# A vision tower on one core: the combine of one group and the attention of the next as one stage, and the first expert's first tiles cut by image

## What was changed

Combine and the next group's attention become one function on each engine (`comb_attention`), in which their steps alternate; the first group's attention and the last group's combine keep their old order. To make room in SBUF and PSUM, the transposed weights have one copy in the merged stage (`cT_hi[0]`, where there were two), the result of the combine is put into a buffer of its own (`fin`, no longer over `hres`), and the combine's products and its final transposes share bank 7. The first two images' logits are kept in the later images' part of `cexp`, so several waits of the dispatch are dropped or moved. The first three hidden tiles of the first expert are each computed for three images (384 columns) inside the last dispatch steps and for the fourth image (128 columns) when its slots are there; before, each was one product of 512 columns after them. The diff is cut to its core.

```diff
+        pT_hi, pT_lo, prob, fin = phase(
+            ("pT_hi", [P, R, NQ], f32r), ("pT_lo", [P, R, NQ], f32r), ("prob", [P, 2, R, NT], f32),
+            ("fin", [P, 2, R, D], f32))
...
-        _, cT_hi0, cT_hi1, cT_lo1, oT, fcls, _, cT_lo0 = phase(
-            ("next_x", [P, 2, R * D + 2 * C * NT], f32),
-            ("cT_hi0", [P, E, NT], f32r), ("cT_hi1", [P, E, NT], f32r), ("cT_lo1", [P, E, NT], f32r),
-            ("oT", [P, 2, C, NT], f32), ("fcls", [G, D], f32), ("gap", [P, 696], f32), ("cT_lo0", [P, E, NT], f32r))
+        _, cT_hi0, _, cT_lo0 = phase(
+            ("next_x", [P, 2, R * D + 2 * C * NT], f32), ("cT_hi0", [P, E, NT], f32r),
+            ("next_g", [P, 6112], f32), ("cT_lo0", [P, E, NT], f32r))
+        cT_hi1, _, cT_lo1 = phase(
+            ("cT_hi1", [P, E, NT], f32r), ("hi_gap", [P, 3088], f32), ("cT_lo1", [P, E, NT], f32r))
...
+        def cT_bank(b, k, attn):
+            return bank(5 + k % 2) if attn and b >= 1 else bank(k)
...
+        def outT_bank(c, attn):
+            return bank(7) if attn else bank(4 + c)
+
+        def fin_bank(attn):
+            return bank(7) if attn else bank(6)
...
+        def logits_sb(b):
+            return cexp[:, b + 2, :, :] if b < 2 else lsb[:, b - 2, :, :]
...
+            def hidden_three(g, j):
+
+                if j % 2 == 0:
+                    pe.wait_ge(w1_split, g * E * (J // 2) + j // 2 + 3)
+                k, jj = j // 2, slice(j % 2 * P, (j % 2 + 1) * P)
+                for c in range(C):
+                    s = slice(c * W, c * W + W - P)
+                    mm3(bank(j)[:, 0:W - P], w1_hi[:, k, c, jj], w1_lo[:, k, c, jj],
+                        slot_hi[:, 0, s], slot_lo[:, 0, s], c == 0, False, shared=True)
+
+            def hidden_fourth(g, j):
+
+                k, jj = j // 2, slice(j % 2 * P, (j % 2 + 1) * P)
+                for c in range(C):
+                    s = slice(c * W + W - P, (c + 1) * W)
+                    m = mm3(bank(j)[:, W - P:W], w1_hi[:, k, c, jj], w1_lo[:, k, c, jj],
+                            slot_hi[:, 0, s], slot_lo[:, 0, s], False, c == C - 1, shared=True)
+                m.then_inc(hidden_ready, 1)
...
+            def comb_out(g, b, c, attn):
+                n, k = g * G + b, 0 if attn else b % 2
+                if c == 0:
+                    pe.wait_ge(cT_split, (n + 1) * E // 2)
+                if c == 0 and b == 0:
+                    pe.wait_ge(ccls_copied, g + 1)
                     pe.wait_ge(eo_split, (g + 1) * E - 1)
-                if b == 1:
-                    pe.wait_ge(ccls_copied, g * 2 + 2)
-                if b >= 1:
+                if c == 0 and b == 1 and not attn:
+                    pe.wait_ge(ccls_copied, g + 2)
+                if not attn and b >= 1:
                     pe.wait_ge(outT_copied, n * C)
-                for c in range(C):
-                    for e in range(E):
-                        if b == 0 and c == 0 and e == E - 1:
-                            pe.wait_ge(eo_split, (g + 1) * E)
-                        o = b * D + c * P
-                        m = mm3(bank(4 + c)[:, 0:NT], slot_hi[:, e, o:o + P], slot_lo[:, e, o:o + P],
-                                cT_hi[b % 2][:, e, :], cT_lo[b % 2][:, e, :], e == 0, e == E - 1)
-                    m.then_inc(outT_ready, 1)
-
-            def comb_fin(g, b):
+                if attn and c == 1:
+                    pe.wait_ge(outT_copied, n * C + 1)
+                if attn and c == 0 and b >= 1:
+                    pe.wait_ge(fin_done, n)
+                for e in range(E):
+                    if b == 0 and c == 0 and e == E - 1:
+                        pe.wait_ge(eo_split, (g + 1) * E)
+                    o = b * D + c * P
+                    m = mm3(outT_bank(c, attn)[:, 0:NT], slot_hi[:, e, o:o + P], slot_lo[:, e, o:o + P],
+                            cT_hi[k][:, e, :], cT_lo[k][:, e, :], e == 0, e == E - 1)
+                m.then_inc(outT_ready, 1)
+
...
+            def comb_attention(g, prev):
+
+                attn_xT(g, 0, prev)
+                attn_xT(g, 1, prev)
+                comb_out(prev, 0, 0, True)
+                attn_g(g, 0, True)
+                comb_out(prev, 0, 1, True)
+                attn_scores(g, 0)
+                comb_cT(prev, 1, 0, True)
+                comb_cT(prev, 1, 1, True)
+                attn_v(g, 0)
+                comb_cT(prev, 1, 2, True)
+                comb_cT(prev, 1, 3, True)
+                attn_g(g, 1, True)
+                comb_fin(prev, 0, True)
+                attn_pT(g, 0, True)
+                comb_out(prev, 1, 0, True)
+                attn_xT(g, 2, prev)
+                attn_scores(g, 1)
+                attn_out(g, 0, True)
+                attn_v(g, 1)
+                comb_out(prev, 1, 1, True)
+                attn_pT(g, 1, True)
+                attn_g(g, 2, True)
+                comb_fin(prev, 1, True)
+                comb_cT(prev, 2, 0, True)
+                comb_cT(prev, 2, 1, True)
+                attn_xT(g, 3, prev)
+                attn_scores(g, 2)
+                comb_cT(prev, 2, 2, True)
+                comb_cT(prev, 2, 3, True)
+                attn_out(g, 1, True)
+                attn_v(g, 2)
+                attn_pT(g, 2, True)
+                attn_g(g, 3, True)
+                comb_out(prev, 2, 0, True)
+                attn_scores(g, 3)
+                attn_v(g, 3)
+                comb_out(prev, 2, 1, True)
+                comb_cT(prev, 3, 0, True)
+                comb_cT(prev, 3, 1, True)
+                comb_fin(prev, 2, True)
+                attn_out(g, 2, True)
+                disp_yT(g, 0)
+                attn_pT(g, 3, True)
+                comb_cT(prev, 3, 2, True)
+                comb_cT(prev, 3, 3, True)
+                disp_logits(g, 0)
+                comb_out(prev, 3, 0, True)
+                disp_logits(g, 1)
+                comb_out(prev, 3, 1, True)
+                disp_lT(g, 0)
+                comb_fcls(prev, True)
+                disp_yT(g, 1)
+                comb_fin(prev, 3, True)
+                attn_out(g, 3, True)
+                disp_logits(g, 2)
+                pe.wait_ge(fcls_done, g)
+
...
+                    if i == IT - 2:
+                        pe.wait_ge(slots_split, (g * IT + IT - 3) * C)
+                        pe.wait_ge(lsb_ready, (g + 1) * IT * R)
+                        hidden_three(g, 0)
+                        hidden_three(g, 1)
                     disp_slots(g, i)
...
 
+                pe.wait_ge(dT_exp, (g + 1) * IT * 2)
+                hidden_three(g, 2)
                 pe.wait_ge(slots_split, (g * IT + IT - 1) * C)
-                pe.wait_ge(dT_exp, (g + 1) * IT * 2)
-                hidden(g, 0, 0)
-                hidden(g, 0, 1)
+                for j in range(AHEAD):
+                    hidden_fourth(g, j)
                 disp_slots(g, IT - 1)
-                for j in range(2, AHEAD):
...
+                    if i == IT - 4:
+                        act.wait_ge(yT_ready, (g + 1) * G)
+                        act.wait_ge(lT_ready, (g * IT + IT - 2) * 2)
+                        act.wait_ge(cexp_ready, (g * G + G - 2) * R + 1)
+                        round_w1(g, 0, 0)
+                        round_w1(g, 0, 1)
...
+            def comb_attention(g, prev):
+
+                link = Link(attn_link, g * A_LINKS)
+                late = Link(disp_link, SETUP_LINKS + g * L_LINKS)
+                attn_front(g, 0, True)
+                expert_lo(prev, E - 1)
+                attn_front(g, 1, True)
+                edge_stats_last(prev)
+                tokens_var(g, 1)
+                tokens_cls()
+                comb_rinv(prev)
+                attn_g(g, 0)
+                tokens_rstd(g, 1)
+                attn_xhat(g, 2, link)
+                attn_mask(g, 0, link)
+                comb_cT(prev, 1, 0, True)
+                comb_cT(prev, 1, 1, True)
+                attn_v(g, 0)
+                comb_cT(prev, 1, 2, True)
+                comb_cT(prev, 1, 3, True)
+                attn_g(g, 1)
+                attn_rinv(g, 0, link)
+                attn_pT(g, 0, True)
+                comb_fin(prev, 0, True)
+                attn_xhat(g, 3, link)
+                attn_front(g, 2, True)
+                attn_mask(g, 1, link)
+                attn_res(g, 0, link, prev)
+                attn_v(g, 1)
+                attn_stats(g, 0, link)
+                attn_rinv(g, 1, link)
+                attn_pT(g, 1, True)
+                attn_g(g, 2)
+                comb_fin(prev, 1, True)
+                comb_cT(prev, 2, 0, True)
+                comb_cT(prev, 2, 1, True)
+                attn_front(g, 3, True)
+                attn_mask(g, 2, link)
+                comb_cT(prev, 2, 2, True)
+                comb_cT(prev, 2, 3, True)
+                attn_res(g, 1, link, prev)
+                attn_v(g, 2)
+                attn_rinv(g, 2, link)
+                attn_pT(g, 2, True)
+                attn_g(g, 3)
```

(191 more changed lines are left out.)

398 lines of the change are left out of this document (233 added, 165 removed).

## What the kernel has to compute

```python
h = edge_map(x)                                   # gray, 3x3 filters, absolute values, sum
h = concatenate([cls_tok, h], axis=1)             # [16, 257, 256]
n = layernorm(h)
scores = (n @ WQ.T) @ (n @ WK.T).T * 256 ** -0.5  # causal, and zeros masked too
h = h + softmax(masked) @ (n @ WV.T)
xn = rmsnorm(layernorm(h), norm_gamma)
logits = einsum('bnd,esd->bnes', xn, rmsnorm(slot_embeds))
dispatch = softmax(logits, axis=1)                # over the tokens
combine = softmax(logits.reshape(b, n, e * s))    # over the 1024 slots
slots = einsum('bnd,bnes->besd', xn, dispatch)
eo = gelu(slots @ w1 + b1) @ w2 + b2              # per expert, hidden width 1024
out = h + einsum('bmd,bnm->bnd', eo, combine)
```

## Baseline

| | before |
|---|---|
| median of 3 runs | 1435.8 us |
| profiled execution, its own time | 1432.4 us |
| span of its profile | 1430.5 us |
| mean granted TensorE clock | 0.975 |
| TensorE busy | 1309.8 us (92%) |
| VectorE busy | 1005.5 us (70%) |
| ScalarE busy | 829.2 us (58%) |
| TensorE's share of the chain that ended last | 71% |

### Profiler output for the unedited kernel

The page is one execution under the profiler, slowest core; times in us unless marked ns, Lnnn a source line. Parts: engine busy times, 40 slices in busy tenths (PEclk is TensorE's granted clock), DMA queues, the critical chain, the costliest instruction groups (busy, mean ns, idle before and its releaser), DMA issues.

```text
span 1430.5 us, 24620 instructions
## 1 busy us (share of the span) xinstructions
PE 1309.8 (92%) x8205; PEld 1155.5 (81%) x8205; DVE 1005.5 (70%) x1919; ACT 829.2 (58%) x1659; POOL 392.9 (27%) x315
## 2 busy tenths in 40 slices
PE   5877979999998889999999798999999788999998
PEld 4766768898897668888898676888889676888888
DVE  6777968768747886778767796777785797444433
ACT  3145866556535776556545677566553587655542
POOL 0002125444202114445301213344410211544420
PEclk9989999999999999999999999999999999999999
DMA  4000024343200013434200003434400001333310
GB/s 156 23 1 1 1 64 147 106 128 113 60 30 1 1 30 125 127 112 135 88 8 24 1 1 107 132 110 120 129 22 31 1 1 45 111 95 99 96 41 30
DMA packets 90385, 94.81 MB, mean 66 GB/s; under 512 B 6804, under 2 KB 82120, under 8 KB 90312
## 3 DMA queue, kind: packets, MB, share of 16 engines
q1 hardware_dynamic: 90312, 93.90, 21.2%
HBM read 86.03 MB, written 4.21 MB: 63 GB/s over the span
## 4 chain that ended last, share of the span: by engine, by line
PE 71%; DVE 15%; ACT 8%; issue 3%; DMA 1%; SPq 1%; DVEq 0%; ACTq 0%
PE ps L492 22%; PE ps L494 21%; PE ps L493 21%; PE ps L497 5%; DVE d_lo L1220 2%; PE ps L511 2%; ACT dT L1034 1%; ACT d_hi L865 1%; DVE tmx L1540 1%; DVE cmx L1531 1%; DVE slot_lo L1571 1%; DVE dT L1556 1%; DVE yT_lo L1220 1%; ACT cexp L1020 1%; DMA xrow<-in_x_dram 1%
## 5 line engine op out<-in xcount | busy, mean ns | idle before, releaser
L492 PE MATMUL ps<-w_hi,hT_lo 128*128 128x256 f32 x1024 | 293.8, 287 | 2.4 <-DVE hT_lo L1220 1.6
L494 PE MATMUL ps<-w_hi,hT_hi 128*128 128x256 f32 x1024 | 289.6, 283 | 0.0
L493 PE MATMUL ps<-w_lo,hT_hi 128*128 128x256 f32 x1024 | 289.2, 282 | 0.0
L443 POOL TENSOR_TENSOR w_lo<-w_in,w_hi 128x512 fp32r<-128x512 f32 x128 | 165.0, 1290 | 294.9 <-ACT w_hi L865 294.9
L1062 ACT ACTIVATE ps<-ps,b1T 128x512 f32<-128x512 f32 x256 | 168.0, 656 | 127.7 <-PE ps L494 127.7
L448 POOL TENSOR_TENSOR w_lo<-w_in,w_hi 128x512 fp32r<-128x512 f32 x128 | 165.8, 1295 | 241.3 <-DVE w_hi L1585 241.3
L1220 DVE TENSOR_TENSOR hT_lo<-ps,hT_hi 128x512 fp32r<-128x512 f32 x256 | 173.9, 687 | 82.5 <-ACT hT_hi L865 73.6
L492 PEld LDWEIGHTS ps<-w_hi,hT_lo 128*128 128x128 f32 x1024 | 195.1, 191 | 26.5 <-DVE eo_f L1592 11.1
L492 PE MATMUL ps<-slot_hi,w_lo 128*128 (+1 forms) x512 | 204.7, 400 | 1.0 <-DVE slot_lo L1571 1.0
L493 PEld LDWEIGHTS ps<-w_lo,hT_hi 128*128 128x128 f32 x1024 | 195.4, 191 | 9.2
L494 PE MATMUL ps<-slot_hi,w_hi 128*128 (+1 forms) x512 | 202.8, 396 | 0.0
(11 more groups left out here) (279 smaller groups left out, 2835.9 us busy)
## 6 DMA issues: line engine op xcount, KB each, us to landing
w_in<-in_L_ffn_w_dram SPq DMA_DIRECT2D x256, 256.0 KB, 2.8
xrow<-in_x_dram SPq DMA_DIRECT2D x14, 768.0 KB, 4.8
b_b<-in_L_ffn_b_dram SPq DMA_DIRECT2D x32, 128.0 KB, 3.1
out_dram<-hres SPq DMA_DIRECT2D x16, 256.0 KB, 2.0
gray<-gray SPq DMA_DIRECT2D x28, 112.0 KB, 2.5
x_p<-in_x_dram SPq DMA_DIRECT2D x2, 768.0 KB, 4.7
sn_n<-n_L_ffn_slot_embeds_dram SPq DMA_DIRECT2D x1, 1024.0 KB, 9.3
gray<-gray SPq DMA_DIRECT2D x28, 15.0 KB, 2.1
```

Of the source, the lines that this page charges most:

```text
L443: nc.gpsimd.tensor_tensor(w1_lo[:, q, :, :], w1_in[:, q % 2, :, :], w1_hi[:, q, :, :].bitcast(f32), ALU.subtract).then_inc(w1_split, 1)
L492: nc.tensor.matmul(o, w_lo, x_hi, start=first, stop=False, skip_group_check=shared)
L493: nc.tensor.matmul(o, w_hi, x_lo, start=False, stop=False, skip_group_check=shared)
L494: return nc.tensor.matmul(o, w_hi, x_hi, start=False, stop=last, skip_group_check=shared)
```

## Measured

Faster: a run takes 1.1% less time than it did.

The changed kernel takes 1419.8 us (median of 4 runs, 1417.63 to 1423.18), against 1435.09 us for the kernel before in the same comparison: the ratio is 0.989, with a 95% interval of 0.9859 to 0.9921. So it is about 15 us faster.

A forecast was written before the change was run, and what follows sets the result against it. TensorE, busy 92% of the span, was taken to bound the kernel. From 1435.8 us, 21 us (passages) plus 10 us (split tiles) less 2 us (added matmuls), net 29, and about 2 us for the clock gave 1405 us, range 1385 to 1430.

The forecast's parts named there:

- 7 us of the 9.1 us lost, times three, 21 us: At each of three passages between groups, combine products fill attention's gaps and win 7 of 9.1 us lost: 21 us.
- the 48 us of that case: Merged stage: each image waits 4 us longer for its single transposed weights, three passages cost 48 us, about 1455 us; slower: 0.11.
- about 2 us for a clock that falls less often: TensorE's clock: falling less often, it wins about 2 us more, on top of the net 29 us.
- three images of the first tiles run inside the idle time, 2.5 us in each of four groups, 10 us: End of dispatch: three images of the first expert's first tiles fill TensorE's idle time, 2.5 us a group, 10 us.
- 18 more matmuls a group, 0.03 us more each, about 2 us in all: Split first tiles: 18 added matmuls a group at an estimated 0.03 us more each give back about 2 us.

## Looking back

### Why the prediction was right in its direction and twice too large in its gain

The forecast was 1405 us, with 1385 to 1430 us as its range; the change brought 1419.8 us from 1435.1 us. Faster was right, the range holds the time, and the gain of about 15 us is half of the 31 us that were summed up.

**The main cause of the gain is the merged stage.** Combine products fill the gaps in the attention of the next group. From the last expert product to the first transposed dispatch weights the three passages took 85.2, 83.8 and 83.6 us before and 78.8 us each after, with the same products. TensorE's waits in them fell from 9.9, 9.7 and 9.5 us to 6.9 us each. With the merged stage alone, the first expert's tiles made as before, the kernel took 1424.5 us (ratio 0.9918, 0.9888 to 0.9949): 11.7 us of the gain are there without the split.

**The step "7 us of the 9.1 us lost, times three, 21 us" was the right mechanism, but mis-sized.** The passages won 16.2 us, and the stage gave some of that back outside itself, as the paragraph on the experts tells. The largest part of what stayed unfilled, 3.0 of 6.9 us, is a new wait. Combine's products and its final transposes share PSUM bank 7, so the second image's products must wait until VectorE has read the first image's result, and VectorE's fixed order put three attention steps ahead of that. TensorE stood still for 3.0 us in each passage, and in the first one the granted clock was then 0.51 for 3.4 us, about its level of 1.2 GHz: combine products started 0.215 us apart there, and 0.12 us apart at 2.4 GHz. With VectorE's read moved ahead of those three steps, and nothing else, the wait fell to 1.5 us and the passages to 77.2, 75.9 and 75.9 us: 7.4 us more, and the kernel took 1409.8 us. In the two passages that won 2.9 us the clock stayed at full speed. The prediction named VectorE's order as the way to a slower kernel, through the single set of transposed weights. The order did hold TensorE, but for the bank: the waits for the low half of the transposed weights (`cT_lo`) were 7.8 us in the whole kernel, where they were 6.7 us before, and not the 48 us of that case.

**The term "about 2 us for a clock that falls less often" was too small, as far as the traces tell.** The mean granted clock of the whole profile, 0.975 before and 0.974 after, hides it, since the start-ups of the two profiles ran at 0.92 and 0.88. In the passages the clock rose from 0.94, 0.96 and 0.96 to 0.98 each. The waits there fell by 8.4 us in all; for the other 7.8 of the 16.2 us the profile names no wait. An estimate of what the clock gave back, from these lengths and clocks alone (length times the share missing to full speed, before less after, as if TensorE had work throughout), is about 7 us. No run changed the clock alone. At the end of dispatch the clock fell to 0.79 over 16 us before; after, it fell to 0.79 over 8 us at the start of the experts, behind a wait for `hT_lo`, the low half of a hidden tile.

**A cost that the prediction left out is in the experts.** They took 179.4 us before and 181.5 us after in the second group, though their products are the same. In the kernel with the merged stage alone it was 181.1 us at full clock, and the first and third groups were alike; but its last group, which no other follows, took 178.9 us, as before (179.0 us). What differs is that the normalization of the next group's first two images now stands in VectorE's order inside the last expert. In the changed kernel's trace it is followed by a late `hT_lo` (at 719.27 us), and TensorE waits 1.1 us there, where it did not wait before. That this order is the reason fits the four groups, but it was not tried alone. In the changed kernel the last group lost 1.2 us too, with a clock of 0.99 instead of 1.00: there the loss goes with the clock behind the wait of the next paragraph.

**The step "three images of the first tiles run inside the idle time, 2.5 us in each of four groups, 10 us" failed.** The idle time was filled, and it came back a few microseconds later: TensorE's waits at the end of dispatch came to 5.0 us before and 4.5 us after. The tiles were ready sooner, but GELU could not start sooner, since ScalarE first makes the last image's combine exponentials and loads another function table. TensorE then waited 2.5 us for the first hidden tile. With the last image's two row maxima taken out of VectorE's order ahead of those exponentials, this wait fell to 1.1 us and the time to 1413.3 us. With the split alone, put into the kernel before, the time rose to 1443.0 us (ratio 1.0065, 1.0041 to 1.0089), but there the split tiles also waited 4.5 us a group for the first weights, which that kernel rounds later. In the changed kernel, where they are rounded earlier, the split may be worth up to the 4.7 us by which the median with the merged stage alone is higher; the two intervals overlap, and the two profiles differ by 2.0 us, so its exact worth stays open. An earlier tile helps only when what it feeds is ready to take it.

The Trainium skill states in "ScalarE: Activation LUTs", section "What ACT_TABLE_LOAD costs", that a table load takes about 1283 ns and a drain about 1380 ns more. The trace agrees on the first, 1.28 us; of a drain it shows nothing, since the load begins 0.02 us after the last exponential's accumulator is read and GELU 0.01 us after the load.

**The step "18 more matmuls a group, 0.03 us more each, about 2 us in all" was too low by half.** The 0.03 us was not read from a row. In the timeline of the changed kernel, TensorE's starts are 0.232 us apart for 512 columns (from 538.08 us), 0.177 for 384 (from 532.41 us) and 0.112 for 128 (from 533.46 us). So a product cut in two costs 0.177 + 0.112 - 0.232 = 0.057 us more, and 18 in each of four groups cost 4.1 us. The kernel's products of 256 and 258 columns start 0.11 to 0.12 us apart as well, so 128 columns are no cheaper than 256 here. The Trainium skill gives a rule for it in "TensorE: Matmul & The Clock Gate", section "LDWEIGHTS (loading the stationary operand)": a weight load takes its columns divided by 1.2, in ns, which is an estimate of 107 ns for 128 columns. The spacing of 0.112 us lies just above that, while the rows of single weight loads of 128 columns, which overlap, last about 0.19 us each.

### What to carry to other kernels

When two stages are merged to fill waits, look for buffers that both now share: a PSUM bank is free only when the reading engine comes to it in its fixed order, so put that read ahead of everything that is not urgent. When work is moved forward to fill a wait, follow its result to its consumer first: if the next engine is still held by other work, the wait only moves. Cutting a product into a wide and a narrow part costs more than its columns say, since here a part of 128 columns took as long as one of 256 (0.112 us), so count it at the measured spacing.

### What the runs showed of the hardware that was not expected

The start-up, from the first instruction to the first group's first transposed dispatch weights, takes 136.0 us in the profile of before (clock 0.92) and 140.6 us in that of the changed kernel (clock 0.88), with 545 and 546 TensorE instructions (window, length, busy us and instructions of each engine, clock, DMA; the second line is the changed kernel):

```profile
0.00:136.00 136.00, 97.02 (x545) 84.84 (x546) 94.70 (x229) 50.90 (x112) 12.17 (x19) 0.92 0.14 47
...
0.00:140.60 140.60, 102.70 (x546) 90.19 (x547) 94.08 (x229) 51.22 (x113) 12.24 (x19) 0.88 0.14 46
```

With the merged stage alone it took 140.7 us (clock 0.88), in the kernel with the earlier read of bank 7 it took 135.6 us (clock 0.92), though these two kernels have the same program up to there. So the profiled pair differs by 9.3 us in span, while the medians differ by 15.3 us: some 4.6 us of the difference go with the clock during start-up, and stages should be compared, over all groups, and not spans.
